# Differential attention with a mixture of experts: layer norms, routing and scatters placed in the main slots, routed tiles two in three slots, second score pair of each half slot in the other order

## The edit

It moves the layer norms of batches 2 to 7 to slots 0, 1, 3, 4, 6 and 7; it puts the routing steps in slots 9 to 17, thirteen of them on GpSimd (with scratch in the routed weights' buffers), and the scatters at three a slot from slot 17. The rows that scatters don't reach are zeroed from a small tile in slots 2 to 14 and not from the probabilities' buffer. Thirteen shared tiles stand in slots -10 to 32 and three in slots 114, 117 and 120; the routed tiles stand in slots 42 to 99, two in every three. In each half slot the order of the second pair of score products is turned: the maximum's before the exponential's. After the last maximum the exponential's products use the two S banks as well. Gathers begin at slot 102.

```diff
     LEAD = 12
-    SH0 = -LEAD
-    RT0 = SH0 + 2 * SH_TILES
-    GATHER0 = RT0 + 2 * RT_TILES + 2
-    COMBINE0 = SLOTS - 16
-    ROUTE0 = -7
-    SCAT0 = -1
-    EARLY = BATCH // 2
+    SH_EARLY = 13
+    SH_AT = [-10, -8, -6, -4, 1, 4, 8, 12, 16, 20, 24, 28, 32, 114, 117, 120]
+    RT_AT = [42 + 3 * r // 2 for r in range(RT_TILES)]
+    TILE_AT = SH_AT[:SH_EARLY] + RT_AT + SH_AT[SH_EARLY:]
+    GATHER0 = RT_AT[-1] + 3
+    COMBINE_AT = [GATHER0 + 6 + 3 * b for b in range(BATCH - 1)]
+    LN_AT = [None, None, 0, 1, 3, 4, 6, 7]
+    PREFIX_AT = 13
+    SCAT0 = 17
+    FILL0, FILLS, FILL_ROWS = 2, 13, 6
+    RING4 = 4 * (SLOTS - LEAD + 1)
...
+        def st_bank(n):
+            return ST[n % 2] if n < RING4 or n % 4 < 2 else S[n % 2]
...
+        R_DVE = {n: 36 + n if n < 14 else 50 + n - 14 for n in range(19)} | {
+            24: 58, 25: 59, 34: 64, 35: 65, 36: 66, 37: 67, 38: 68, 39: 69, 40: 70}
+        R_POOL = {n: 13 if n < 24 else 14 for n in (19, 20, 21, 22, 23, 26, 27, 28, 29, 30, 31, 32, 33)}
...
+                if FILL0 <= slot < FILL0 + FILLS:
+                    sp.dma_start(xs.rearrange("(p n r) d -> n p r d", p=P, n=FILLS)[slot - FILL0],
+                                 xst[0][:, 0:1, :].to_broadcast([P, FILL_ROWS, D])).then_inc(s_fill, 16)
...
@@ gpsimd @@
                 if slot >= SCAT0:
-                    for i in range(4):
+                    for _ in range(3):
                         if scat < TOPK * NT:
-                            gp.wait_ge(s_mx, 4 * (slot + LEAD) + 1 + i)
                             scatter(scat)
                             scat += 1
...
@@ scalar @@
-            for b in range(1, EARLY):
-                normalise(b)
-                copy_xT(b)
+            copy_xT(1)
+            gate_exp(0, 2, O)
...
+                r = routed(tile_at(slot))
+                if r is not None:
+                    copy_xsT(r)
                 j = tile_at(slot - 1)
                 if j is not None:
                     tanh_half(j)
...
@@ vector @@
-            for b in range(2, EARLY):
-                ln_stats(b)
-                ln_bias(b)
...
-                x = EARLY + slot + LEAD
-                if x < BATCH:
+                x = norm_at(slot)
+                if x is not None:
                     ln_stats(x)
                 for k in range(4):
                     if slot + LEAD < SLOTS:
                         row_max(slot + LEAD, k)
-                    if slot >= ROUTE0:
-                        for _ in range(2):
-                            if step < R_STEPS:
-                                route(step)
-                                step += 1
+                    for n in range(R_STEPS):
+                        if R_DVE.get(n) == 4 * slot + k:
+                            route(n)
...
@@ tensor @@
-                if n >= 2:
+                if n >= RING4 + 4:
+                    pe.wait_ge(s_p, n - 3)
+                elif n >= RING4 + 2:
+                    pe.wait_ge(s_mx, 4 * SLOTS)
+                elif n >= 2:
                     pe.wait_ge(s_p, n - 1)
...
             for slot in range(-LEAD, SLOTS + POST):
                 for k in range(4):
+                    if k % 2 and slot + LEAD < SLOTS:
+                        score_max(slot + LEAD, k)
                     if 0 <= slot < SLOTS:
                         score_exp(slot, k)
-                    if slot + LEAD < SLOTS:
+                    if k % 2 == 0 and slot + LEAD < SLOTS:
                         score_max(slot + LEAD, k)
...
                     if k == 3:
                         j = tile_at(slot - 1)
                         if j is not None:
                             down(j)
-                        j = tile_at(slot + 1)
-                        if j is not None and j >= SH_TILES:
-                            do_xsT(j - SH_TILES)
+                        x = norm_at(slot)
+                        if x is not None:
+                            do_xT(x)
+                        r = routed(tile_at(slot + 1))
+                        if r is not None:
+                            do_xsT(r)
                         j = tile_at(slot)
                         if j is not None:
                             up(j, 0)
                             up(j, 1)
```

More of the change, by code:

```diff
@@ L68, in differential_attention_moe_block, with routed, shared, norm_at @@
     ys = nc.dram_tensor("ys", (ROWS, D), f32, kind="Internal").ap()
-    def tile_slot(j):
-        return SH0 + 2 * j if j < SH_TILES else RT0 + 2 * (j - SH_TILES)
     def tile_at(slot):
[L74 to L78, removed]
+        return TILE_AT.index(slot) if slot in TILE_AT else None
+    def routed(j):
+        return j - SH_EARLY if j is not None and SH_EARLY <= j < SH_EARLY + RT_TILES else None
+    def shared(j):
+        if j is None or routed(j) is not None:
+            return None
+        return j if j < SH_EARLY else j - RT_TILES
+    def norm_at(slot):
+        return LN_AT.index(slot) if slot in LN_AT else None
     ctx = ExitStack()
@@ L105, in differential_attention_moe_block @@
         wsh = sb("wsh", [P, 3 * FF])
-        wrt = [sb(f"wrt{i}", [P, 3 * FF]) for i in range(NW)]
+        wrt_all = sb("wrt_all", [P, NW * 3 * FF])
+        wrt = [wrt_all[:, i * 3 * FF:(i + 1) * 3 * FF] for i in range(NW)]
         base = sb("base", [P, NT, D])
@@ L141, in differential_attention_moe_block, with scratch @@
         ysb = [sb(f"ysb{i}", [P, 2, D]) for i in range(2)]
[L143 to L144 removed]
+        def scratch(at, blocks):
+            return wrt_all[:, at * NT * E:(at + blocks) * NT * E].rearrange("p (i e) -> p i e", e=E)
+        eg, gate, hot1, hot2 = [scratch(i, 1) for i in range(4)]
+        scan = [scratch(6, 2), scratch(4, 2)]
+        pre = scratch(8, 1)
         cand = sb("cand", [P, NT, E])
         hot = sb("hot", [P, NT, E])
[L147 removed]
         rank = sb("rank", [P, E])
@@ L256, in _ @@
             sp.dma_start(woT[:, :], wo).then_inc(s_small, 16)
+            sp.dma_start(wsh[:, :], wexp[E]).then_inc(s_wsh, 16)
             load_x(2)
-            load_x(3)
-            sp.dma_start(wsh[:, :], wexp[E]).then_inc(s_wsh, 16)
-            load_x(4)
             sp.wait_ge(s_pads, 2)
             lay_half(0, 0)
-            load_x(5)
             lay_half(0, 1)
-            load_x(6)
-            load_x(7)
+            for b in range(3, BATCH):
+                load_x(b)
             sp.wait_ge(s_ones, 1)
@@ L274, in _ @@
             sp.wait_ge(s_pz, 1)
[L275 to L278, removed]
             for slot in range(-LEAD, SLOTS + POST):
@@ L293, in _, with over @@
                     lay_m(2 * (b + 1))
-                j = tile_at(slot + 3)
-                if j is not None and j >= SH_TILES:
[L296 to L301, removed]
+                if FILL0 <= slot < FILL0 + FILLS:
+                    sp.dma_start(xs.rearrange("(p n r) d -> n p r d", p=P, n=FILLS)[slot - FILL0],
+                                 xst[0][:, 0:1, :].to_broadcast([P, FILL_ROWS, D])).then_inc(s_fill, 16)
+                r = routed(tile_at(slot + 3))
+                if r is not None:
+                    load_tile(r)
+                r = routed(tile_at(slot - 2))
+                if r is not None:
+                    store_y(r)
+                if slot - 1 in COMBINE_AT:
+                    store_out(COMBINE_AT.index(slot - 1))
             store_out(BATCH - 1)
             sp.wait_ge(s_out, 16 * BATCH)
+        def over(col, width):
+            return col.unsqueeze(2).to_broadcast([col.shape[0], col.shape[1], width])
         @block.gpsimd
@@ L369, in gather, with route @@
                     gp.wait_ge(s_v, BATCH)
+                if b == BATCH - 1 and t == 0 and k == 0:
+                    gp.wait_ge(s_h3, TILES)
                 G.indirect_dma_start(gbuf[b][:, k, t, :], None, ys[:, :],
                                      bass.IndirectOffsetOnAxis(ap=slot_i[:, k, QT * b + t:QT * b + t + 1], axis=0)).then_inc(s_g[b], 16)
+            def route(n):
+                gp.wait_ge(s_rt, n)
+                if n == 19:
+                    gp.wait_ge(s_pc, 1)
+                if 19 <= n < 24:
+                    a, c, d = scan[(n - 19) % 2], scan[(n - 18) % 2], 1 << (n - 19)
+                    G.tensor_tensor(c[:, NT:2 * NT, :], a[:, NT:2 * NT, :], a[:, NT - d:2 * NT - d, :], ALU.add).then_inc(s_rt, 1)
+                if 26 <= n < 29:
+                    a, c, d = ecnt[(n - 26) % 2], ecnt[(n - 25) % 2], 1 << (n - 26)
+                    G.tensor_tensor(c[:, E:2 * E], a[:, E:2 * E], a[:, E - d:2 * E - d], ALU.add).then_inc(s_rt, 1)
+                if n == 29:
+                    G.tensor_scalar(ebase[:, :], ecnt[1][:, E - 1:2 * E - 1], float(TOK), None, ALU.mult).then_inc(s_rt, 1)
+                if n == 30:
+                    G.tensor_tensor(cand[:, :, :], scan[1][:, NT - 1:2 * NT - 1, :],
+                                    ebase[:, :].unsqueeze(1).to_broadcast([P, NT, E]), ALU.add).then_inc(s_rt, 1)
+                if n == 31:
```

(105 more changed lines are left out.)

131 lines of the change are left out of this document (46 added, 85 removed).

## The program it belongs to

```python
def block(x, Wq, Wk, Wv, norm_w, Wo, bo, dw, Wg, Ws1, Ws3, Ws2, We1, We3, We2):
    # x: (8, 512, 128) float32; 8 heads of 16, each with two maps of 8; 8 experts, 256 hidden, top 2
    xn = layernorm(x)
    qs = (xn @ Wq.T).reshape(b, s, 8, 2, 8); ks = (xn @ Wk.T).reshape(b, s, 8, 2, 8)
    vs = (xn @ Wv.T).reshape(b, s, 8, 16)
    scores = einsum('bqhif,bkhif->ibhqk', qs, ks) * 8 ** -0.5
    atts = softmax(scores, axis=-1)
    o = einsum('bhqk,bkhe->bqhe', atts[0] - dw * atts[1], vs)
    rms = rsqrt(mean(o * o, axis=(-2, -1), keepdims=True) + eps)
    attn = ((o * rms * norm_w).reshape(b, s, 128) @ Wo.T + bo) * (1.0 - dw)

    xf = xn.reshape(4096, 128)
    gates = sigmoid(xf @ Wg)
    vals, idx = top_k(gates, 2); vals = vals / vals.sum(-1, keepdims=True)
    shared = silu(xf @ Ws1) * (xf @ Ws3) @ Ws2
    # h: every expert's silu(xf @ We1) * (xf @ We3); w: vals at idx, else 0
    routed = einsum('tef,efd,te->td', h, We2, w)
    return x + attn + (shared + routed) / 3
```

## Baseline

| | before |
|---|---|
| median of 3 runs | 788.86 us |
| profiled execution | 789.04 us |
| its span | 787.2 us |
| mean granted TensorE clock | 0.872 |
| TensorE products busy (PE) | 671.5 us, 85% |
| VectorE (DVE) | 492.9 us, 63% |
| ScalarE (ACT) | 411.2 us, 52% |
| GpSimd (POOL) | 213.7 us, 27% |
| chain that ended last | PE 68%, DVE 16%, issue 7%, ACT 3% |

### Its profile

How to read it: one execution, slowest core, us unless ns; L and a number is a source line. 1 busy time by engine, 2 the same in 40 slices (tenths; PEclk the granted TensorE clock), 3 DMA queues, 4 the chain that set the end, 5 groups by cost and what they waited for, 6 DMA issues and landing times.

```text
span 787.2 us, 11104 instructions
## 1 busy us (share of the span) xinstructions
PE 671.5 (85%) x3570; PEld 352.8 (45%) x3570; DVE 492.9 (63%) x1039; ACT 411.2 (52%) x799; POOL 213.7 (27%) x274
## 2 busy tenths in 40 slices
PE   6766778878999999999999999999999758657885
PEld 5544445434455455554545554555454323222222
DVE  5565976556567667767776677677667744446222
ACT  3321003445546666666666676676666544334453
POOL 4652006666611001000100010001000465446511
PEclk8565757899889999999999999999999986779558
DMA  5343002122140414141523241333232111012200
GB/s 154 104 172 142 0 3 94 43 70 68 42 138 15 144 46 149 42 148 43 147 70 121 73 127 68 121 92 125 68 122 70 27 42 27 26 43 67 62 27 15
DMA packets 41714, 62.15 MB, mean 79 GB/s; under 512 B 7032, under 2 KB 25592, under 8 KB 41272
## 3 DMA queue, kind: packets, MB, share of 16 engines
q1 hardware_dynamic: 37560, 53.04, 21.5%
q0 software_dynamic: 4096, 8.40, 3.7%
HBM read 27.46 MB, written 16.52 MB: 56 GB/s over the span
## 4 chain that ended last, share of the span: by engine, by line
PE 68%; DVE 16%; issue 7%; another core or an unknown queue 4%; ACT 3%; POOL 1%; DMA 0%; DVEq 0%; SPq 0%; ACTq 0%
PE ST L959 16%; PE F L1004 14%; PE O L973 13%; PE F L1015 8%; PE S L945 7%; DVE rowmax L696 5%; DVE ub L718 3%; DVE hid L727 3%; PE F L918 2%; ACT probs L518 1%; PE F L887 1%; PE F L882 1%; ACT xn L434 1%; PE F L988 1%
## 5 line engine op out<-in xcount | busy, mean ns | idle before, releaser
L696 DVE TENSOR_REDUCE rowmax<-S 128x1 f32<-128x512 f32 x512 | 340.2, 683 | 218.4 <-PE S L945 182.8
L518 ACT ACTIVATE probs<-ST 128x512 f32<-128x512 f32 x512 | 279.0, 594 | 117.7 <-PE ST L959 97.1
L959 PE MATMUL ST<-qop,kop 64*128 64x512 f32 x512 | 205.8, 488 | 42.8 <-ACT probs L518 25.3
L945 PE MATMUL S<-kop,qop 62*128 62x512 f32 x512 | 212.3, 499 | 19.4 <-DVE rowmax L696 18.1
L959 PEld LDWEIGHTS ST<-qop,kop 64*128 64x128 f32 x512 | 83.3, 198 | 157.7 <-issue 86.6
L973 PE MATMUL O<-probs,vop 128*32 128x512 f32 x1024 | 152.8, 667 | 0.0
L336 POOL TENSOR_SCALAR o_inv<-o_inv,ndw 128x8 f32<-128x8 f32 x32 | 10.3, 322 | 406.8 <-DVE o_inv L742 406.6
L945 PEld LDWEIGHTS S<-kop,qop 62*128 62x128 f32 x512 | 85.4, 198 | 42.9 <-DVE rowmax L696 36.6
L358 POOL DMA_INDIRECT xs<-xn,slot_i x64 | 62.0, 968 | 86.2 <-DVE rowmax L696 71.5
L1004 PE MATMUL F<-xsT,wrt 128*128 128x256 f32 x312 | 77.8, 392 | 0.0
L1004 PEld LDWEIGHTS F<-xsT,wrt 128*128 128x128 f32 x312 | 56.1, 189 | 18.7 <-issue 12.7
(11 more groups left out here) (131 smaller groups left out, 562.1 us busy)
## 6 DMA issues: line engine op xcount, KB each, us to landing
wrt<-in_wexp SPq DMA_DIRECT2D x39, 384.0 KB, 3.1
qop<-qparts SPq DMA_DIRECT2D x64, 128.0 KB
kop<-kparts SPq DMA_DIRECT2D x64, 128.0 KB
xs<-probs SPq DMA_DIRECT2D x3, 1664.0 KB, 9.0
xst<-xs SPq DMA_DIRECT2D x39, 128.0 KB, 3.0
ys<-ysb SPq DMA_DIRECT2D x39, 128.0 KB, 1.7
base<-in_x SPq DMA_DIRECT2D x8, 256.0 KB, 3.5
out_x<-base SPq DMA_DIRECT2D x8, 256.0 KB
```

What stands on the lines that cost most here:

```text
L518: A(probs[:, n % NP, :], ST[n % 2][:, :], ACT.Exp, scale=SCALE).then_inc(s_p, 1)
L696: V.reduce_max(rowmax[hf][:, 1 - k % 2, q // 2 % HC, (2 * q + k // 2) % QT:(2 * q + k // 2) % QT + 1], S[n % 2][:, :], AX).then_inc(s_mx, 1)
L945: mm(S[n % 2][:, :], qop[b % 2][at:at + TERMS, c, t * P:(t + 1) * P], kop[b % 2][at:at + TERMS, c, :], start=True, stop=True, tile_positio ...
L959: mm(ST[n % 2][:, :], kop[b % 2][at:at + BAND, c, t * P:(t + 1) * P], qop[b % 2][at:at + BAND, c, :], start=True, stop=True, tile_position ...
```

## Timing with the edit

Change in run time: +5.2%.

The kernel became slower: 823.37 us, the median of 10 runs (814.59 to 828.2), against 788.74 us before (10 runs, 773.78 to 792.47). The ratio is 1.0516, with a 95% interval of 1.0435 to 1.0596. The forecast was 764 us.

What follows compares the result with a forecast made beforehand. The prediction took TensorE to bound the kernel in the middle but not at both ends; its terms, -35 + 12 + 10 + 9 - 10 - 10 = -24 us, gave 764 us, range 735 to 792.

Steps and rivals of the forecast that it cites:

- The step that failed: Routed tiles, 78 slots into 58: squeezing 39 tiles saves nothing itself, each costing 3.1 us of TensorE wherever it stands.
- The hand-over: Routed tiles in adjacent slots: the second's tokens must leave their bank first, about 0.5 us for 20 pairs, +10 us.
- The lead: Twelve lead slots: without four layer norms, the routing and two shared tiles they take 60 us, 35 less.
- The moved layer norms: Slots after the lead: six layer norms of about 2 us return there, +12 us.
- The turned pair: Score products in each slot: successive products alternate between the two row bands, 0.1 us a slot, -10 us.
- Three late shared tiles against four score banks: Tail, TensorE clock 0.65: three shared tiles add 9 us; four score banks instead of two give back about 10.
- The other side as named: Slots freed of tiles: TensorE too thin, clock falls, about 40 slots lose 1 us each, 804 us; slower by over 1%: 0.12.

## Looking back

### Why the prediction was wrong

**The main cause.** The routed tiles were moved from one slot in two (slots 20 to 96) to two slots in three (42 to 99). That edit alone, made in the kernel before, took it from 787.6 to 841.3 us, a ratio of 1.067 (1.058 to 1.076). This is more than the whole loss of 34.6 us; a gain in the lead, the twelve slots ahead of slot 0, makes up for part of it.

**The step that failed.** The prediction said that squeezing 39 tiles from 78 slots into 58 "saves nothing itself" and costs 10 us for a hand-over, because a tile's 3.1 us of TensorE cost the same wherever they stand. So it took the slots that the tiles left to become as much cheaper as the slots that they entered became dearer. That holds only where TensorE is the limit on both sides. With the tiles moved alone, slots 42 to 99 took 60.0 us more, but slots 20 to 41 only 11.7 less. In the dense slots TensorE was the limit already (263.45 of 273.70 us busy), so the eleven tiles added there pay in full: its busy time in the changed kernel is 295.99 us, 32.5 more, and its idle time went from 10.3 to 37.5, 16.7 of it at the hand-over below. In the emptied slots the limit passes to the loop between a score product and its reader. TensorE then waits for ScalarE's exponentials and VectorE's maxima (9.7 and 4.0 us in 22 slots), the products run side by side less often (they hold TensorE for 45.5 us and not 34.5), and a slot falls only from 4.84 to 4.31 us. A tile in such a slot had been mostly filler: 34 us of tile products cost 11.7 us of time there.

**The hand-over** was in the prediction, at 10 us: where two tiles stand in adjacent slots, the second one's tokens must be copied out of their bank before the first one's products may start. TensorE waited 16.7 us for that copy in slots 42 to 99. With the copy made a quarter of a slot earlier, the wait fell to 4.0 us and these slots took 9.3 us less. The term was right in kind and near in size, and it is the smaller part of the 59.8.

**What the prediction left out.** It has no term for the scatters. The diff does not only move them: it also drops the wait that let GpSimd issue a scatter only after one more row maximum. Without it GpSimd issues twelve in a row, and part of the way through VectorE and ScalarE stand still until the run is over, waiting for signals of TensorE that come late: in one case after seven, for 8.7 and 7.3 us. Slots 20, 24, 28 and 32 took 9.0, 11.2, 9.8 and 12.7 us. With that one wait put back the changed kernel took 801.6 us for 823.4; with it taken out of the kernel before, that kernel took 816.5 us for 787.6. This is the second cause, 22 us.

**The lead** was right: the prediction put it at 60 us in place of 95.4, 35 less, and from the first maximum's product to the first exponential's it took 59.1. The end of slot -1 came 41.7 us earlier (81.0 for 122.7 us) and not 35, since that first product also starts at 21.3 and not at 28.3 us, with two layer norms fewer ahead of it; the prediction did not count this. No run made this part of the change alone; three profiles with it have slot -1 end at 76.0 to 81.0 us, four without it at 119.8 to 123.9. One piece of the old lead was not seen. In the lead of the kernel before, one 128 x 4 instruction of VectorE took 7.08 us while GpSimd ran six additions of the bias beside it, and a slot with it 16.1 us; in the changed kernel the longest of these instructions takes 0.63 us. Order of time in the kernel before:

```profile
55.35 7.36 POOL L328 TENSOR_TENSOR base<-base,bo_row 128x512 f32<-128x512 f32 x6
55.65 7.08 DVE L588 SCALAR_TENSOR_TENSOR nbias<-mv,rstd 128x4 f32<-128x4 f32 x1
```

The Trainium skill (GPSIMD Engine Reference, section 8, "Key points") says that GpSimd shares its ways to the on-chip memory with VectorE, which matters for VectorE instructions with two inputs there. This trace agrees: the instruction has two such inputs and lasted as long as the additions.

**The smaller terms.** The moved layer norms were put at 12 us more; slots 0 to 19 as a whole, which also lost shared tiles and gained routing, took 2.9 us less. The turned pair was put at 10 us less; alone in the kernel before it gave a ratio of 0.998 (0.994 to 1.002), so no gain that can be told from zero and at most about 5 us. Three late shared tiles against four score banks were put at 9 against 10; from slot 116 to the end the profiles show 3.4 us less, but slots 100 to 115, with the first of these tiles and the gathers, 7.6 us more, and no run told them apart.

**The other side as named.** The prediction's strongest way to a slower kernel was a fallen clock in the slots freed of tiles. With the tiles moved alone, those slots ran at 0.98 of the full clock and took 94.8 us for 106.5, so a fallen clock there is not what that edit lost by. Under the scatters the changed kernel's clock was 0.85 there, 0.88 with the scatters paced, but the stops came first: TensorE waited 5.99 us for ScalarE, and the product after that took 0.79 us and not 0.50.

**Sum over the profiled executions**, in us: lead -41.7, slots 0 to 19 -2.9, slots 20 to 41 +21.8, slots 42 to 99 +59.8, slots 100 to 115 +7.6, the rest -3.4; together +41.2, the difference of the spans. The medians differ by 34.6; the profiled execution of the changed kernel took 830.24 us, 6.9 above its median.

**What stays open.** The changed kernel with its late routing and the tiles at one slot in two was not tried: the last tile would stand in slot 118 and push the gathers past the last scores, so that more than the squeeze would change. What bounds an emptied slot is read from the waits before the score products; no run tested it.

### What to carry to other kernels

Work that fills the gaps of a loop costs little there and its full price where the engine has no gaps: before moving it, take from the windows the idle time of the bounding engine on both sides, and ask what the emptied stretch will be bound by then (here a slot without a tile took 4.31 us, though TensorE's busy time less the tiles' 34 us, over 22 slots, is (102.70 - 34) / 22 = 3.1). A wait that looks needless for correctness can be a pacer; see what an engine does without it, above all one that issues indirect DMAs. Moving a schedule's parts singly shows which part carries the loss: here one edit cost 53.7 us and another 22 us, beside a gain of 42 in the lead.

### What the runs showed of the hardware that was not expected

Long runs of indirect DMAs issued by GpSimd bring VectorE, ScalarE and TensorE to a stop that mostly lasts until the run is over or up to 4 us more. The longest time without a TensorE product, from a run's start to 4.5 us behind its end, over the seven profiled executions: 28 in a row 14.0 us (kernel before, its scatters no longer waiting for maxima); 12 in a row 1.0 to 8.5 us and over 5 in 24 of 28 runs, gathers as well as scatters; 8 in a row 0.7 to 4.2 us; 3 in a row at most 1.5 us. The length is not all: two runs of 16 cost 2.9 and 6.9 us. The kernel before has it in its gathers, three times 12 in a row in slots 102 to 112, and TensorE has no product there for 5.5, 5.2 and 7.0 us.

What comes late is the signal of a TensorE product to the engine that reads it. In 400 to 640 us of the changed kernel, with no such run, each of 168 products for a maximum has its signal recorded at most 0.05 us after its end by the model. In the twelve scatters at 260 us two of these signals came over 8 us late, and in the 28 scatters one came over 16 us late (133.5 and 150.11 us). In the first case TensorE had begun eight further products long before, so it looks as if the signal is held and not the product; some signals of these stretches are missing from the record, and the ends are modelled.

The Trainium skill (Trainium Architecture — The Big Picture, "What this means for kernel authors") says that the engines are independent unless a semaphore stands between them. These traces agree in that the stopped engines wait for semaphores of TensorE, recorded at 276.54 and 277.93 us; that GpSimd's run delays them, though none of these waits is for GpSimd, is what they add. What holds the signals back was not found: the spans of GpSimd's work are rough, and no run took the data movement away and left the issuing.
